# Splitting the score product of an attention + mixture-of-experts kernel into two narrower ones, and spreading VectorE's weight work

## The diff under test

The score product becomes two: `score_of`, 64 key columns, of all four tiles into bank 1, with one bias product of 256 columns ahead of them in place of two of 128; and `skip`, 136 columns, into banks 3 and 4, where the attention product is added. The 16 copies of the identity beside the keys (`xk`), which GpSimd wrote, are gone. From group 2 on the bias product and two tiles' scores of the next group stand between the turning of the probabilities and the attention product; the other two behind it, and `skip` behind the turning of x. `base_next` of the group before moves ahead of `probT`, and `totals` from the end of step 4 to the start of step 5. On VectorE the maximum is one reduction instead of two, its scaling comes behind the first of the norm's statistics, and the weights' pieces (centring, the low halves) and the scale's steps, which stood in blocks, are put one by one between steps that wait for one another. Four centrings move from step 4 to later ones. Some of the small waits, copies and transfers around them are reordered.

```diff
-        SC = KEYS + D + E
-        xk = sb("xk", [P, B, SC])
+        kq = sb("kq", [P, CTX_TILES * P])
-        def pair(g, b):
-            return bank[(1, 4, 3)[(2 * g + b) % 3]][:, 0:2 * SC].rearrange("p (q n) -> p q n", q=2)
+        def attn(b, q):
+            return bank[3 + b][:, q * (D + E):(q + 1) * (D + E)]
-        NONE = ((),) * 4
-        LESS_LAST = {2: ((0,), (), (), (1, 2, 3, 4)), 3: ((), (), (), (5, 6, 7))}
-        CENTRE = {4: ((), (), (), (0,)), 5: ((), (1,), (2,), (3,)), 6: ((), (), (4,), (5,)), 7: ((6,), (), (7,), ())}
-        UP_LO = {7: ((), (3,), (), ()), 8: ((4,), (5,), (), ())}
+        LESS_LAST = {2: {2: (0,), 16: (1,), 17: (2,), 21: (3,)}, 3: {3: (4,), 5: (5,), 7: (6,), 9: (7,)}}
+        CENTRE = {5: {10: (0,), 11: (1,), 12: (2,), 13: (3,), 14: (4,), 15: (5,), 17: (6,), 18: (7,), 19: (8,), 20: (9,),
+                      21: (10, 11)},
+                  6: {10: (12,), 11: (13,), 12: (14,), 13: (15,), 21: (16, 17, 18, 19)},
+                  7: {1: (20,), 2: (21,), 3: (22,), 4: (23,), 5: (24,), 6: (25,), 7: (26,), 8: (27,), 10: (28,), 11: (29,),
+                      12: (30,), 13: (31,)}}
+        UP_LO = {7: {14: (3,)}, 8: {4: (4,), 6: (5,), 8: (6,), 10: (7,)}}
...
-            eng.wait_ge(c_wrc, 1)
-            eng.tensor_copy(xk[:, :, KEYS:], ident_wr[:, :].rearrange("p (a n) -> p a n", a=1).to_broadcast([P, B, D + E])
-                            ).then_inc(s_ones, 1)
...
-            def scores(g, b):
...
-                eng.matmul(pair(g, b)[:, :, 0:KEYS], sdT[n][:, :], kb_tile[n][:, at:at + 2, :], start=True, stop=False,
-                           skip_group_check=True)
-                eng.wait_ge(s_xT, g + 1)
-                for i in tiles:
-                    t = mm_beside(pair(g, b)[:, i % 2, :], xT[g % 2][:, i * P:(i + 1) * P], xk[:, 2 * g + b, :])
-                if b == 1:
+            def score_bias(g):
+                if g >= 1:
+                    eng.wait_ge(s_prob, g)
...
+                mm(bank[1][:, 0:GT * KEYS], sdT[n][:, :],
+                   kb_tile[n][:, g * GT - first:(g + 1) * GT - first, :].rearrange("p i k -> p (i k)"), stop=False)
+            def score_of(g, tiles):
+                eng.wait_ge(s_xT, g + 1)
+                for i in tiles:
+                    b = 2 * g + i // 2
+                    t = mm(bank[1][:, i * KEYS:(i + 1) * KEYS], xT[g % 2][:, i * P:(i + 1) * P],
+                           kq[:, b * KEYS:(b + 1) * KEYS], False, i == GT - 1)
+                if GT - 1 in tiles:
                     t.then_inc(p_score, 1)
+            def skip(g):
+                if g >= 1:
+                    eng.wait_ge(s_x2, g)
+                for i in range(GT):
+                    mm_beside(attn(i // 2, i % 2), xT[g % 2][:, i * P:(i + 1) * P], ident_wr[:, :], i % 2 == 0)
...
             for n in range(1, GROUPS + 1):
                 if n == 1:
                     ranks(0)
+                if n >= 2:
+                    base_next(n - 2)
+                if n == 5:
+                    totals()
                 if n < GROUPS:
                     probT(n)
+                    if 1 < n < GROUPS - 1:
+                        score_bias(n + 1)
+                        score_of(n + 1, range(GT // 2))
                     if n in (3, 6):
                         from_act(eng, f"values{n // 3}")
                     attend(n)
...
                 if n == 2:
-                    base_next(0)
                     ranks(1)
+                if n == 1:
+                    score_bias(n + 1)
                 if n < GROUPS - 1:
-                    scores(n + 1, 0)
+                    score_of(n + 1, range(GT // 2 if n > 1 else 0, GT))
                 if n > 2:
-                    base_next(n - 2)
...
                 if n < GROUPS - 2:
                     xT_(n + 2)
                 if n < GROUPS - 1:
-                    scores(n + 1, 1)
+                    skip(n + 1)
...
                 if n == 4:
-                    totals()
                     w_rows(1, 0)
...
-                for b in range(2):
-                    t = eng.tensor_reduce(smax[:, 2 * b:2 * b + 2], pair(g, b)[:, :, 0:KEYS], AX.X, ALU.max)
-                smx.up(t)
+                smx.up(eng.tensor_reduce(smax[:, :], bank[1][:, 0:GT * KEYS].rearrange("p (i k) -> p i k", i=GT),
+                                         AX.X, ALU.max))
...
-            def stats2(g):
-                eng.wait_ge(s_x2, 2 * g + 2)
+            def stats2(g, scores=None):
+                if scores is not None:
+                    maxima(scores)
+                eng.wait_ge(s_x2, g + 1)
                 for i in range(GT):
                     t = eng.bn_stats(st[:, i, :], x2[:, g * GT + i, 0:D])
+                    if i == 0 and scores is not None:
+                        max_scaled(scores)
...
             for n in range(1, GROUPS + 1):
-                if 2 < n < GROUPS:
-                    max_(n)
-                stats2(n - 1)
-                weights(n, 0)
+                stats2(n - 1, n if 2 < n < GROUPS else None)
+                weights(n, 2)
                 if 2 < n < GROUPS:
                     normed(n)
-                if n == 5:
-                    weight_scale()
                 if n <= 2:
                     max_(n)
                 for k in range(7):
                     root2_(k, n - 1)
+                    if n == 5:
+                        weight_scale(k)
+                    weights(n, 3 + k)
                 logits(n - 1)
+                weights(n, 10)
                 logits_bias(n - 1)
+                weights(n, 11)
...
-            w_up_lo(6)
-            w_up_lo(7)
             w_down_lo(4)
```

More of the change, by code:

```diff
@@ L120, in build @@
         vb_row = sb("vb_row", [1, D + E])
-        SC = KEYS + D + E
-        xk = sb("xk", [P, B, SC])
-        xk_flat = xk[:, :, :].rearrange("p b n -> p (b n)")
+        kq = sb("kq", [P, CTX_TILES * P])
         kb = sb("kb", [TILES, B, KEYS])
@@ L133, in build @@
         sdT = [sb(f"sdT{n}", [c, P]) for n, c in enumerate((FIRST, TILES - FIRST))]
-        rl = [xk_flat[:, n * F // 2:(n + 1) * F // 2].bitcast(F16).rearrange("p (c n) -> p c n", c=FC) for n in range(2)]
+        rl = [kq[:, n * F // 2:(n + 1) * F // 2].bitcast(F16).rearrange("p (c n) -> p c n", c=FC) for n in range(2)]
         vo = sb("vo", [P, CTX_TILES, D + E])
@@ L155, in build @@
         be2_diag = sb("be2_diag", [P, GT * D])
-        behind_rl = [xk_flat[:, F + n * GT * D // 2:F + (n + 1) * GT * D // 2].bitcast(BF16) for n in range(7)]
-        part_rows, part_rows2, part_low = behind_rl[0], behind_rl[1][0:2 * GT * E, :], behind_rl[2][0:GT * E, :]
-        parts = xk_flat[:, F + 3 * GT * D // 2:F + 5 * GT * D // 2].bitcast(BF16).rearrange("p (g n e) -> p g n e", n=4, e=GT * E)
+        part_rows = sb("part_rows", [P, GT * D], BF16)
+        part_rows2 = sb("part_rows2", [2 * GT * E, GT * D], BF16)
+        part_low = sb("part_low", [GT * E, GT * D], BF16)
+        parts = sb("parts", [P, GROUPS, 4, GT * E], BF16)
         ss = sb("ss", [P, 2 * FC + 1])
@@ L201, in build @@
         gate = sb("gate", [P, K, TILES])
-        shares = xk_flat[:, F + 5 * GT * D // 2:F + 7 * GT * D // 2].rearrange("p (k g i e) -> p k g i e", k=K, g=GROUPS, i=GT)
+        shares = sb("shares", [P, K, GROUPS, GT, E])
         partsT = zero_rows[:, :, :].rearrange("p n r -> p (n r)")[:, 0:GROUPS * P].bitcast(BF16)
@@ L530, in sync @@
                         tile_rows(j)
-                if g in (3, 5):
-                    h = g // 4
+                eng.wait_ge(s_lo, g + 1)
+                eng.dma_start(pay[g % 2][:, 1, :, 0:2 * D], pay[g % 2][:, 0, :, 0:2 * D]).then_inc(s_copy[g % 2], 16)
+                if g in (3, 4):
+                    h = g - 3
                     eng.wait_ge(s_rows_, h + 1)
@@ L777, in xT_ @@
                 t.then_inc(p_xT, 1)
-            def scores(g, b):
+            def score_bias(g):
                 n, first = (0, 0) if g * GT < FIRST else (1, FIRST)
-                if 2 * g + b >= 3:
-                    eng.wait_ge(s_x2, 2 * g + b - 2)
-                if g in (0, FIRST // GT) and b == 0:
+                if g >= 1:
+                    eng.wait_ge(s_prob, g)
+                if g in (0, FIRST // GT):
                     eng.wait_ge(s_sel, n + 1)
                     from_act(eng, f"sdT{n}")
-                    eng.wait_ge(s_ones, 4)
-                tiles = range(2 * b, 2 * b + 2)
-                at = g * GT + 2 * b - first
-                eng.matmul(pair(g, b)[:, :, 0:KEYS], sdT[n][:, :], kb_tile[n][:, at:at + 2, :], start=True, stop=False,
-                           skip_group_check=True)
+                mm(bank[1][:, 0:GT * KEYS], sdT[n][:, :],
+                   kb_tile[n][:, g * GT - first:(g + 1) * GT - first, :].rearrange("p i k -> p (i k)"), stop=False)
+            def score_of(g, tiles):
                 eng.wait_ge(s_xT, g + 1)
                 for i in tiles:
```

(143 more changed lines are left out.)

3 lines of the change are left out of this document (removed).

## The program it belongs to

```python
# x (16, 256, 128), ctx (16, 64, 128)
kp, vp, qp = ctx @ Wk.T, ctx @ Wv.T + bv, layernorm(x) @ Wq.T + bq
x = x + softmax(qp @ kp.T / sqrt(128)) @ vp @ Wo.T + bo
xt = layernorm(x).reshape(-1, 128)                  # 4096 tokens
probs, idx = top_k(softmax(xt @ Wr + br), 2)        # of E = 8
probs = probs / probs.sum(-1, keepdims=True)
h = layernorm(relu(xt @ W1[e] + b1[e])) * g1[e] + be1[e]     # F = 512
y = layernorm(relu(h @ W2[e] + b2[e])) * g2[e] + be2[e]
out = x + sum over the token's two experts of probs * y
```

## Where the time went without the edit

| | us |
|---|---|
| time, median of 3 (297.2 to 300.11) | 297.57 |
| the profiled execution: its time / its span | 300.53 / 298.8 |
| TensorE matmul busy | 247.1 (83%) |
| VectorE busy | 246.1 (82%) |
| ScalarE busy | 215.3 (72%) |
| GpSimd busy | 192.2 (64%) |

### Its profile

One profiled execution on the slowest core, in us unless ns is written; L12 is line 12 of the kernel. 1 busy time (PEld: TensorE's weight loads), 2 busy tenths in 40 slices (PEclk: granted clock), 3 DMA queues, 4 the chain that ended last, 5 costly groups with the idle time before them and its releaser, 6 DMA issues.

```text
span 298.8 us, 9992 instructions
## 1 busy us (share of the span) xinstructions
PE 247.1 (83%) x2765; PEld 193.0 (65%) x2768; DVE 246.1 (82%) x1109; ACT 215.3 (72%) x799; POOL 192.2 (64%) x302
## 2 busy tenths in 40 slices
PE   2788558898799767976987999999999797999980
PEld 2354346555466534456876988999999786999520
DVE  0758947765678698987998989999999797999996
ACT  1355536674945768864989998999999797999820
POOL 8802275746463655777676876788887675878550
PEclk9999655557855775699999999999999999999995
DMA  6996294121311332345222323233334656452338
GB/s 171 340 289 206 63 313 154 55 64 54 125 53 53 91 107 71 88 95 127 57 65 53 77 62 74 57 76 75 75 73 66 185 146 134 130 145 65 98 114 281
DMA packets 48801, 34.56 MB, mean 116 GB/s; under 512 B 26934, under 2 KB 42870, under 8 KB 48747
## 3 DMA queue, kind: packets, MB, share of 16 engines
q1 hardware_dynamic: 39100, 22.83, 27.7%
q0 software_dynamic: 6592, 9.00, 10.7%
q10 hardware_dynamic: 3056, 2.11, 2.4%
HBM read 15.14 MB, written 12.02 MB: 91 GB/s over the span
## 4 chain that ended last, share of the span: by engine, by line
PE 31%; POOL 22%; issue 16%; DVE 11%; DMA 7%; SPq 6%; ACT 5%; POOLq 2%; DVEq 0%; ACTq 0%
PE bank L726 13%; PE bank L730 13%; POOL answers L684 10%; POOL words_of L710 7%; POOL slot_rows L672 4%; SPq L520 4%; PE bank L791 2%; DMA x_tok<-in_x 2%; DMA kb_room<-slot_rows 2%; SPq L553 1%; DVE w2f L1620 1%; DMA answers<-vo,words_of 1%; PE bank L776 1%; DMA w_mean<-w_sums 1%; ACT w1l L1193 1%
## 5 line engine op out<-in xcount | busy, mean ns | idle before, releaser
L672 POOL DMA_INDIRECT slot_rows<-pay,pos x64 | 65.8, 1027 | 44.8 <-DVE pos L1575 27.4
L684 POOL DMA_INDIRECT answers<-vo,words_of x71 | 69.8, 984 | 32.4 <-ACT vo L1363 21.2
L726 PE MATMUL bank<-kb_room,w1h 128*128 128x128 f16 x568 | 55.0, 219 | 9.2 <-DMA kb_room<-slot_rows 3.8
L730 PE MATMUL bank<-w2h,rh 128*128 x284 | 51.4, 219 | 2.2 <-ACT w2l L1099 1.6
L726 PEld LDWEIGHTS bank<-kb_room,w1h 128*128 x568 | 42.2, 97 | 15.9 <-issue 10.4
L730 PE MATMUL bank<-rh 128*128 128x129 f16 x284 | 51.5, 220 | 0.0
L730 PE MATMUL bank<-w2l,rh 128*128 x284 | 51.4, 219 | 0.0
L726 PE MATMUL bank<-kb_room,w1l 128*128 128x128 f16 x284 | 51.1, 219 | 0.0
L1321 ACT ACTIVATE rh<-bank 128x512 f16<-128x512 f32 x71 | 41.9, 590 | 11.3 <-PE bank L726 9.5
L1839 DVE SCALAR_TENSOR_TENSOR xk<-bank,rh 128x512 f16<-128x512 f32 x71 | 47.9, 674 | 0.0
L710 POOL DMA_DIRECT2D words_of<-slot_rows x71 | 40.7, 575 | 4.9 <-issue 4.6
(11 more groups left out here) (260 smaller groups left out, 612.3 us busy)
## 6 DMA issues: line engine op xcount, KB each, us to landing
x_tok<-in_x SPq DMA_DIRECT2D x8, 256.0 KB, 6.8
w1f<-in_L_ffn_W SPq DMA_DIRECT2D x2, 1024.0 KB, 9.3
pay<-pay SPq DMA_DIRECT2D x8, 256.0 KB, 2.7
w1f<-answers SPq DMA_DIRECT2D x8, 256.0 KB
w2f<-answers SPq DMA_DIRECT2D x8, 256.0 KB, 3.3
kb_room<-slot_rows SPq DMA_TRANSPOSE x71
words_of<-slot_rows POOLq DMA_DIRECT2D x71, 1.0 KB
answers<-vo,words_of POOLq DMA_INDIRECT x71
```

The source lines that it names most:

```text
L672: eng.indirect_dma_start(slot_words, bass.IndirectOffsetOnAxis(ap=pos[:, g % 2, k, i:i + 1], axis=0), pay[g % 2][:, k, i, :].bitcast(U32), ...
L684: eng.indirect_dma_start(answers, bass.IndirectOffsetOnAxis(ap=words_of[:, j % NW, 0:1], axis=0), z[j % NZ], None).then_inc(s_ans[j % NZ], 16)
L726: return eng.matmul(dst, lhsT, rhs, start=start, stop=stop)
L730: return eng.matmul(dst, lhsT, rhs, start=start, stop=False, skip_group_check=True)
```

## On the chip

Change in run time: -5.1%.

The changed kernel took 284.16 us (median of 4, 280.62 to 286.8) against 297.97 us for the kernel before (median of 4, 297.2 to 300.11): a ratio of 0.949, 95% interval 0.938 to 0.960. Runs of one program lie up to 4% apart, the slower ones at a lower granted clock, and the ratios compare only the faster runs of both kernels. The profiled execution of the changed kernel took 286.8 us, its slowest; its span is 285.0 us.

What follows compares the result with a forecast made beforehand. The prediction took TensorE to bound the first stage (busy 18.41 of 20 us from 80 to 100 us). Its terms, 3 + 2 + 1 + 1 - 2 = 5 us, took 297.6 to 292.6 us; it predicted 292.5 us, range 288.5 to 297.5.

Steps and rivals of the forecast that it cites:

- the later groups at 1 us: First stage, later groups: they wait less for probabilities (7.2 us in 4 waits), of which 1 us was counted as won.
- Filling the wait for the copy, 3 us: First stage: bias and two tiles' scores fill TensorE's wait for the turned probabilities' copy (6.3 us); 3 us won.
- The first two groups, 1 us each: First stage, first two groups: the 136 columns leave the path to the maximum, about 1 us won in each.
- The totals, 1 us: First stage: moving the totals behind work that is ready frees perhaps 1 us once.
- the split's price: Score products: perhaps 0.3 us of bias product saved a group, which a second load of each x tile may eat.
- What was set against it, 2 us: First stage: the attention product starts about 1 us later in some groups, a loss of 2 us in all.
- the way to the slower side: VectorE's pieces delay mask and positions, TensorE waits at the ranks, x2 comes later: 301 us; slower given 0.07.
- What held: Second stage, TensorE busy 111.93 of 120 us: unchanged, and starting earlier by about the 5 us won in the first.

## Afterwards

### Why the prediction was wrong: the ring of waits was sized as a queue of TensorE's work

**The main cause.** The next group's scores now end before TensorE takes up the ranks, the turning of x and the 136-column products. Before, VectorE's maximum waited for all of that, ScalarE's exponentials for the maximum, and TensorE for the probabilities at the end of that ring: 7.2, 13.9 and 7.2 us of waits from 20 to 112 us, partly at the same time, now 0.2, 2.4 and 5.4. With TensorE's old order in the group loop put back, and everything else of the change left in, the kernel took 295.2 us (290.5 to 297.3) beside 295.4 for the kernel before, against 284.2 (280.6 to 286.8) for the changed kernel. With the last scores alone behind the wide products, VectorE waited 12.1 us for scores and the median was 290.2 us; one of its four runs, 284.8, was as fast as the changed kernel, so how much of the gain this one place carries is less sure than that the order carries it.

**What failed: the later groups at 1 us, and a fixed clock.** The forecast took 80 to 100 us, where TensorE was busy 18.41 of 20 us, for the whole stage, and so counted only what fills TensorE's own gaps: 1 us for less waiting for probabilities in the later groups. In other steps TensorE waited up to 3.3 us for probabilities and VectorE up to 3.5 us for scores, and the order that this term stood for is worth about 11 us when it is put back as a whole, less an estimated 2 or 3, as that kernel still had the first turning of the probabilities 2.8 us earlier (18.98 us in place of 21.78) and took the time of the kernel before all the same. From the kernel before to the changed one, the turning of the probabilities came 2.0 us earlier in step 1 of the group loop, 5.8 in step 2, 8.0 in step 3 and 13.8 in step 7. The sum also had no term for TensorE's clock. TensorE's wait for the probabilities alone fell by 1.8 us, and all its idle time ahead of the second stage from 28.9 to 24.2 us; the larger part of the 12.6 us won there is busy time of TensorE, 92.5 us in place of 100.3.

**The clock.** Ahead of the second stage TensorE stood at 1.2 GHz for 75.1 us before and for 51.2 us after, and the same eight 136-column products take 2.02 us there and 1.09 at 2.4 GHz. The order brings a part of this: with the old one put back it was 64.9 us. How much of the gain comes by way of the clock is not shown; two estimates can be made. Nine runs of the kernel before on one chip went from 293.7 us at a mean granted clock of 0.902 to 302.6 at 0.849, which is about 0.27 us for each us more at the lower level, so 24 us less would be worth about 6 us. And at nearly equal clocks, 0.901 and 0.902, the kernel before took 294.3 and 293.7 us, where the changed kernel took 286.8 at 0.901 and 283.5 at 0.907: 7 to 11 of the 13.8 us are there without the clock, which leaves it 3 to 7. Both compare unlike runs, on chips that may differ. The one try at moving the clock alone, with small products in TensorE's waits of the kernel before, lowered the time at the lower level to 61.4 us, took 297.7 us (290.8 to 301.6), and proves nothing either way.

The Trainium skill's page "TensorE: Matmul & The Clock Gate" (section "What's actually happening") calls the lower level the default that activity releases. From kernel to kernel that agrees in direction, with idle time and time at the lower level both down. Inside a run it is not so plain: from 80 to 100 us the kernel before had TensorE busy 18.41 of 20 us at a granted clock of 0.57, and the kernel with the small products had it busy for 14.4 of 15 us from 18 to 33 us, all at 1.2 GHz.

**Filling the wait for the copy, 3 us.** The largest term, and no run shows it. The wait did fall, from 5.8 to 1.8 us, but with the early scores alone taken back it rose to 6.2 us and the kernel took 283.0 us, no more than the changed kernel's 284.2. TensorE still had 5.4 us of waits for probabilities and 6.5 for the mask behind it, so what is won at one place can be waited for at the next.

**The first two groups, 1 us each.** The right sign, too small, and with a cause missing. The first maximum came at 15.65 in place of 18.68 us. One us of it goes with the narrower scores. The other two were GpSimd's copy of the replicas, which the change removes: from 10.93 to 12.94 us it held a two-input step of VectorE, which took 1.90 us and now takes 0.17. In the kernel before (VectorE, then GpSimd):

```profile
11.06 1.90 DVE L1458 SCALAR_TENSOR_TENSOR ve<-within,apart 128x8 f32<-128x8 f32 x1
```

```profile
10.93 2.01 POOL L652 COPY xk<-ident_wr 128x2176 f32<-128x2176 f32 x1
```

Put back alone, the copy made such a step take 1.95 us, the first maximum came at 17.71 us, one us ahead of the kernel before, and the kernel took 285.2 us (281.4 to 287.1), from which it can't be told how much of the 2 us reaches the end. The Trainium skill's page "SBUF — State Buffer" (section "SBUF: two separate sides") has VectorE and GpSimd take turns on a shared pair of ports, held for a whole instruction, where the VectorE step has two SBUF inputs and the GpSimd instruction reads SBUF; the trace agrees, as both held steps have two SBUF inputs, the copy reads SBUF, and each step ends within 0.1 us of the copy. The forecast gave the copy no price, though one row of the trace before, a step of 8 elements with 1.90 us, showed it.

**The totals, 1 us, and the split's price.** The totals' move had nothing of its own that shows: with it and the step called base_next put back the kernel took 285.1 us. The split was forecast at about nil, and at 2.4 GHz it is: a group's bias product, narrow and wide products take 0.69 + 1.10 + 1.09 = 2.88 us, where two bias products and the products of 200 columns took 2.84. At 1.2 GHz, with the scores in two pairs, it costs TensorE about half a us a group: 1.22 + 2 x 1.11 + 2.02 = 5.46 us, where it was 2 x (0.79 + 1.70) = 4.98.

**What was set against it, 2 us, and the way to the slower side.** The mask did arrive later for TensorE, whose wait for it grew from 4.6 to 6.5 us over the first stage, as the way to the slower side said. The stage became shorter all the same. VectorE's pieces, blamed for it, are not the reason either: in blocks they gave 282.0 us and the same wait, 6.6 us. The 301 us named for that way do not come out of its own terms either: 1 us in each of six groups gives 303.6 us from the 297.6 before, or 298.6 from the 292.6 forecast.

**What held.** The second stage was nearly unchanged, 169.6 and 168.4 us from its start, and moved forward as a whole with the first. It had TensorE busy for 111.93 us of the 120 from 160 us on, and its last 19 us stood at a mean granted clock of 0.83 before and 0.86 after, so it is not quite without a break and not all at full clock.

### What to carry to other kernels

In a pipeline where several engines wait for each other in a ring, ask of every product on the busiest engine who waits for its end, and put first what another engine needs first; a wide product that bundles an urgent result with one needed later makes the urgent one late. Don't take a stretch where one engine is 92% busy for the whole stage: read the wait in each step, and follow the chain once around the ring, counting each stretch of time once, as the waits of different engines overlap. Busy time of TensorE is not a fixed amount either: it fell by 7.8 us here for much the same products. A short instruction with a long duration in the trace may be a held one: look at what GpSimd does at that moment, and what the change does to it.

### What the runs showed of the hardware

A GpSimd copy of 128 x 2176 f32 (2.0 us) held VectorE's two-input step on 128 x 8 elements nearly for its whole length, 1.90 to 1.95 us in place of 0.17. And the same program differs by several us with its granted clock: runs of the changed kernel go from 280.6 us at a mean clock of 0.920 to 286.8 at 0.901. In the kernel with the small products the clock fell at about 17 us, where the kernel before kept its upper level to about 33 us in its profiled run, and the first mask came 6 us later. Differences of 2 us between kernels are hard to tell here.
